# A tiled ViT layer on eight cores: image 0's patches asked for at once, token-attention exponentials in PSUM, and the odd head's scaling on ScalarE

**Trace summary.** One profiled execution on the slowest core, in us unless ns is written; L12 is line 12 of the kernel. 1 busy time (PEld: TensorE's weight loads), 2 busy tenths in 40 slices (PEclk: granted clock), 3 DMA queues, 4 the chain that ended last, 5 costly groups with the idle time before them and its releaser, 6 DMA issues.

```text
span 411.3 us, 9093 instructions; the slowest of 8 cores (406.6 to 411.3 us)
## 1 busy us (share of the span) xinstructions
PE 351.3 (85%) x3000; PEld 213.9 (52%) x3000; DVE 299.8 (73%) x843; ACT 259.9 (63%) x573; POOL 302.8 (74%) x408
## 2 busy tenths in 40 slices
PE   5678977769786999999898999999998997878875
PEld 2554744334244765454567554545574564564644
DVE  0439969578887796989996786999889974545523
ACT  2353458777865778778646866886768868433140
POOL 4381577689989799998696879978889999470500
PEclk9999989999988999999999999999999999899999
DMA  7399110957682694757736721598587557900421
GB/s 181 91 268 288 39 41 2 209 91 135 108 130 53 117 130 78 103 105 122 124 67 151 128 46 35 102 130 140 93 159 129 109 96 134 131 12 0 59 77 44
DMA packets 138030, 43.78 MB, mean 106 GB/s; under 512 B 124444, under 2 KB 136448, under 8 KB 137984
## 3 DMA queue, kind: packets, MB, share of 16 engines
q1 hardware_dynamic: 137984, 43.21, 56.5%
HBM read 12.03 MB, written 1.81 MB: 34 GB/s over the span
## 4 chain that ended last, share of the span: by engine, by line
POOL 31%; PE 16%; DVE 14%; DMA 13%; issue 10%; SPq 8%; ACT 6%; DVEq 0%; POOLq 0%; ACTq 0%
POOL parts L2576 14%; DMA probsT<-parts 8%; POOL probs L2567 6%; DMA patches<-xt 4%; DVE probs L1904 3%; PE rest L561 2%; POOL patches_l L2518 2%; POOL sw L2591 2%; PE rest L563 2%; PE rest L562 2%; SPq L400 2%; POOL sw_hl L2598 2%; DMA identb_s<-identb 2%; DVE score L1873 2%; ACT parts L1359 1%
## 5 line engine op out<-in xcount | busy, mean ns | idle before, releaser
L2576 POOL TENSOR_TENSOR parts<-probs,parts 128x441 f16<-128x441 f32 x112 | 113.2, 1039 | 15.1 <-ACT parts L1359 14.1
L1349 ACT ACTIVATE probs<-probs,nmx 128x441 f32<-128x441 f32 x112 | 72.8, 653 | 12.8 <-DVE nmx L1904 12.6
L1359 ACT ACTIVATE parts<-probs 128x441 f16<-128x441 f32 x112 | 59.2, 569 | 31.7 <-DMA probsT<-parts 21.9
L2567 POOL TENSOR_SCALAR probs<-probs,rec 128x441 f32<-128x441 f32 x112 | 69.4, 638 | 11.7 <-DVE rec L1912 11.7
L1904 DVE CUSTOM_DVE_ANT_0 probs<-scores,mask 128x441 f32<-128x441 f32 x112 | 63.8, 612 | 15.0 <-POOL parts L2576 6.2
L2518 POOL TENSOR_TENSOR patches_l<-patches,patches_h 128x768 f16<-128x768 f32 x16 | 26.4, 1660 | 17.6 <-ACT patches_h L1275 17.6
L1873 DVE MATCH_REPLACE8 score<-top,score 128x441 f32<-128x441 f32 x64 | 38.0, 602 | 0.0
L1871 DVE MAX8 top<-score 128x8 f32<-128x441 f32 x64 | 36.2, 607 | 0.3
L561 PE MATMUL front<-wtok_h,patches_h 128*128 128x256 f16 x96 | 26.9, 280 | 6.7 <-POOL patches_l L2518 6.1
L561 PE MATMUL front<-zT_h,wqkv_h 128*128 128x441 f16 x64 | 22.5, 351 | 6.5 <-DVE q_l L1783 3.3
L562 PE MATMUL front<-wtok_l,patches_h 128*128 128x256 f16 x96 | 26.9, 280 | 0.0
(11 more groups left out here) (311 smaller groups left out, 1109.6 us busy)
## 6 DMA issues: line engine op xcount, KB each, us to landing
patches<-xt SPq DMA_DIRECT2D x12, 384.0 KB, 5.4
patches<-xt SPq DMA_DIRECT2D x8, 192.0 KB, 4.0
out<-h SPq DMA_DIRECT2D x3, 384.0 KB
probsT<-wqkv SPq DMA_DIRECT2D x1, 1024.0 KB, 8.5
probsT<-parts SPq DMA_TRANSPOSE x62, 4.2
probsT<-wqkv SPq DMA_DIRECT2D x1, 512.0 KB, 9.5
probsT<-wfx SPq DMA_DIRECT2D x1, 512.0 KB, 9.2
probsT<-wxT SPq DMA_DIRECT2D x1, 512.0 KB, 10.2
```

The lines of the kernel that those rows point to most:

```text
L1349: A_(probs[probs_place(i, s)][:, j, :], probs[probs_place(i, s)][:, j, :], ACT.Exp, scale=-1.0, bias=nmx[:, n:n + 1], accum_out=den[:, n:n ...
L1359: A_(parts[s % 2][:, 0, j * NP:j * NP + TOKENS], probs[probs_place(i, s)][:, j, :], ACT.Copy).then_inc(part_high, 1)
L2567: G_.tensor_scalar(probs[probs_place(i, s)][:, j, :], probs[probs_place(i, s)][:, j, :], rec[:, n:n + 1], 1.0, ALU.mult, ALU.mult).then_in ...
L2576: G_.tensor_tensor(parts[s % 2][:, 1, own], probs[probs_place(i, s)][:, j, :], parts[s % 2][:, 0, own], ALU.subtract)\
```

**Timings so far.**

- time, median of 3 runs: 413.71 us (413.26 to 415.9)
- profiled execution: 413.74 us
- its span, slowest core: 411.3 us (cores 406.6 to 411.3)
- TensorE matmuls busy: 351.3 us, 85%
- GpSimd busy: 302.8 us, 74%
- VectorE busy: 299.8 us, 73%
- ScalarE busy: 259.9 us, 63%
- chain that ended last: GpSimd 31%, TensorE 16%, VectorE 14%, DMA 13%, issue 10%

**Task.**

```python
# x: (32, 3, 336, 336) -> 441 patches of 768 values an image, E = 256
h = patches @ W.T + b
# kNN attention: 8 heads of 64, each token sees its 32 nearest tokens of layernorm(h)
x = layernorm(h)
d2 = x2[:, :, None] + x2[:, None, :] - 2 * einsum('bnc,bmc->bnm', x, x) + big * eye(N)
adj = top 32 of -d2 in each row
dots = where(adj, einsum('bhnd,bhmd->bhnm', q, k) * SCALE, -inf)
h = h + softmax(dots) @ v @ Wout + bout
# slice (token) attention: 8 heads, 64 slices
x = layernorm(h)
slice_weights = softmax(((x @ W_x + b_x) @ W_slice + b_slice) / temp)
slice_token = einsum('bhnc,bhng->bhgc', x @ W_fx + b_fx, slice_weights)
slice_token = slice_token / (slice_weights.sum(axis=2)[..., None] + 1e-5)
attn = softmax(einsum('bhgc,bhkc->bhgk', q, k) * SCALE)      # 64 x 64 a head
h = h + einsum('bhgk,bhkc,bhng->bhnc', attn, v, slice_weights) @ W_out + b_out
```

**Modification.** The two halves of `wtok` are asked for from ScalarE's queue, each with a semaphore of its own, in place of one count over all five first constants. Image 0's four patch tiles are asked for at the start: tiles 2 and 3 go to the score buffer, which is still unused, so that the two patch places are free for image 1 as soon as image 0's first two tiles have their low parts. The scaling of a step's odd tile moves to a ScalarE copy with a scale; the even tile stays on GpSimd. Token attention's exponentials go to the free half of the PSUM bank that holds its scores. Dummy matmuls are fewer at the start and moved to a bank of another ring near the end, with more of them there. All engines' lists are reordered, as is the order in which PSUM slots are handed out.

```diff
@@ sync engine @@
-                if i * NT + t >= 2:
-                    sp.wait_ge(patch_low, i * NT + t - 1)
+                if i > 0:
+                    sp.wait_ge(patch_low, t + 1 if i == 1 and t < 2 else i * NT + t - 1)
...
             def load_first():
-                sp.dma_start(*first_consts[0]).then_inc(first_in, 16)
                 load(0, 0)
-                for t, dram in first_consts[1:]:
+                load(0, 1)
+                for t, dram in first_consts[2:]:
                     sp.dma_start(t, dram).then_inc(first_in, 16)
-                load(0, 1)
...
             load(0, 3)
             load(1, 0)
             load_qkv()
+            load(1, 1)
             load_rest()
-            load(1, 1)
@@ patches' place @@
+        early = [score[:, :, :].rearrange("p t n -> p (t n)")[:, n * KT * P:(n + 1) * KT * P]
+                 .rearrange("p (k n) -> p k n", k=KT) for n in range(2)]
+
+        def patches_of(i, t):
+
+            return early[t - 2] if i == 0 and t >= 2 else patches[t % 2][:]
@@ TensorE @@
             def tok(i, t):
-                if i == t == 0:
-                    pe.wait_ge(wtok_high, 2)
-                    keep_warm(3, front.bank("tok", 0, 0))
-                    pe.wait_ge(wtok_split, 2)
...
                 for k in range(KT):
+                    if i == t == k == 0:
+                        pe.wait_ge(wtok_high, 1)
+                        keep_warm(3, bank_)
+                    if i == t == 0 and k % (KT // 2) == 0:
+                        pe.wait_ge(wtok_split, 1 + k // (KT // 2))
@@ ScalarE @@
+            for n in range(2):
+                act.dma_start(*first_consts[n]).then_inc(wtok_in[n], 16)
...
             def setup_tok(n):
-                act.wait_ge(first_in, 16 * len(first_consts))
+                act.wait_ge(wtok_in[n], 16)
...
+            def scale_odd(i, s):
+
+                act.wait_ge(rec_ready, i * STEPS + s + 1)
+                n = 2 * probs_place(i, s) + 1
+                own = probs[probs_place(i, s)][:, 1, :]
+                A_(own, own, ACT.Copy, scale=rec[:, n:n + 1]).then_inc(odd_scaled, 1)
+
             def high_parts(i, s):
...
-                for j in range(2):
-                    act.wait_ge(scaled, i * TILES + 2 * s + j + 1)
+                for j, ready in enumerate((scaled, odd_scaled)):
+                    act.wait_ge(ready, i * STEPS + s + 1)
...
             def token_exp(i):
-                act.wait_ge(*rest.gone("s2", i, 0))
+                act.wait_ge(attn_shifted, i + 1)
+                aexp = rest.bank("s2", i, 0)[:, PAIRS * SLICES:2 * PAIRS * SLICES].rearrange("p (c k) -> p c k", c=PAIRS)
                 A_(aexp, ash, ACT.Exp, scale=SCALE).then_inc(attn_exped, 1)
...
@@ GpSimd @@
             def scale_probs(i, s):
 
                 pool.wait_ge(rec_ready, i * STEPS + s + 1)
-                for j in range(2):
-                    n = 2 * probs_place(i, s) + j
-                    G_.tensor_scalar(probs[probs_place(i, s)][:, j, :], probs[probs_place(i, s)][:, j, :], rec[:, n:n + 1], 1.0,
-                                     ALU.mult, ALU.mult).then_inc(scaled, 1)
+                n = 2 * probs_place(i, s)
+                G_.tensor_scalar(probs[probs_place(i, s)][:, 0, :], probs[probs_place(i, s)][:, 0, :], rec[:, n:n + 1], 1.0,
+                                 ALU.mult, ALU.mult).then_inc(scaled, 1)
@@ TensorE's list, one of many such moves @@
-            tok(1, 2)
-            tok(1, 3)
             scores(0, 0)
             scores(0, 1)
+            tok(1, 2)
+            scores(0, 2)
+            tok(1, 3)
```

More of the change, by code:

```diff
@@ L275, in build @@
         flat = attnT[:, :, :].rearrange("p a b -> p (a b)")
-        ash, aexp = [flat[:, n * 256:(n + 1) * 256].rearrange("p (c k) -> p c k", c=PAIRS) for n in range(2)]
+        ash = flat[:, 0:256].rearrange("p (c k) -> p c k", c=PAIRS)
         flat = probsT[:, :, :, :, :].rearrange("p a b c d -> p (a b c d)").bitcast(fp32)
@@ L310, in build @@
         setup_banks = score_banks[2:]
+        wtok_in, early_in = [[sem(f"{x}{n}") for n in range(2)] for x in ("wtok_in", "early_in")]
         first_in, qkv_in, consts_in = sem("first_in"), sem("qkv_in"), sem("consts_in")
@@ L589, in warm_up @@
             def warm_up():
-                for _ in range(4):
+                for _ in range(3):
                     mm(setup_banks[0][:, :], width_s[:], token[:, :, :], start=True, stop=True)
@@ L1016, in _ @@
             proj(0, 1)
-            proj(0, 2)
-            tok(2, 0)
-            proj(0, 3)
             scores(1, 4)
             scores(1, 5)
+            proj(0, 2)
+            proj(0, 3)
+            tok(2, 1)
             turn_z2(0, 0)
-            tok(2, 1)
+            vals(1, 1)
+            scores(1, 6)
+            tok(2, 2)
             logits(0, 0)
-            scores(1, 6)
+            tok(2, 3)
             logits(0, 1)
-            tok(2, 2)
+            qk(1, "k", 3)
+            turn_z2(0, 1)
+            turn_z(2, 0)
             fxs(0, 0)
-            fxs(0, 1)
+            vals(1, 2)
             scores(1, 7)
-            tok(2, 3)
-            turn_z2(0, 1)
-            vals(1, 2)
             vals(1, 3)
             scores(1, 8)
-            scores(1, 9)
+            fxs(0, 1)
+            turn_z(2, 1)
+            norms(2)
             logits(0, 2)
[L1038 to L1044, removed]
             gram(2, 0)
             gram(2, 1)
+            logits(0, 3)
+            scores(1, 9)
+            fxs(0, 2)
             qk(2, "q", 0)
             qk(2, "q", 1)
+            scores(1, 10)
+            fxs(0, 3)
             pv(1, 0)
-            scores(1, 10)
-            scores(1, 11)
             gram(2, 2)
@@ L1115, in _ @@
             gram(3, 1)
-            qk(3, "k", 0)
+            qk(3, "q", 0)
+            qk(3, "q", 1)
+            fxs(1, 3)
             pv(2, 0)
@@ L1274, in high_patches @@
                 take_wait()
-                A_(patches_h[t % 2][:], patches[t % 2][:], ACT.Copy).then_inc(patch_high, 1)
+                A_(patches_h[t % 2][:], patches_of(i, t), ACT.Copy).then_inc(patch_high, 1)
             def z(i, g):
@@ L1476, in _ @@
             high_patches(2, 0)
-            setup_products_out()
             exps(0, 0)
+            exps(0, 1)
+            high_q(0, 2)
+            scale_odd(0, 0)
             high_v(0, 0)
-            exps(0, 1)
-            high_v(0, 1)
+            high_parts(0, 0)
+            high_patches(2, 1)
             z(1, 0)
             z(1, 1)
-            high_q(0, 2)
+            scale_odd(0, 1)
+            high_parts(0, 1)
+            high_v(0, 1)
             high_v(0, 2)
-            high_parts(0, 0)
-            high_parts(0, 1)
-            high_k(0, 2)
             masks(0, 1)
@@ L1492, in _ @@
             exps(0, 3)
+            scale_odd(0, 2)
+            high_parts(0, 2)
+            high_k(0, 2)
+            scale_odd(0, 3)
+            high_parts(0, 3)
             high_k(0, 3)
-            high_parts(0, 2)
-            high_q(0, 3)
             high_z(1, 0)
             exps(0, 4)
-            high_parts(0, 3)
-            norms(1)
             high_z(1, 1)
             exps(0, 5)
+            scale_odd(0, 4)
             high_parts(0, 4)
+            high_k(1, 0)
+            norms(1)
+            scale_odd(0, 5)
+            high_parts(0, 5)
             exps(0, 6)
-            high_parts(0, 5)
-            high_k(1, 0)
-            high_k(1, 1)
             exps(0, 7)
+            scale_odd(0, 6)
             high_parts(0, 6)
+            high_q(0, 3)
+            scale_odd(0, 7)
+            high_q(1, 0)
+            high_parts(0, 7)
             exps(0, 8)
-            high_parts(0, 7)
             exps(0, 9)
+            scale_odd(0, 8)
+            scale_odd(0, 9)
             high_parts(0, 8)
@@ L1514, in _ @@
             high_parts(0, 9)
+            high_k(1, 1)
+            high_q(1, 1)
             exps(0, 11)
-            high_q(1, 0)
-            high_q(1, 1)
-            high_out(0, 0)
+            scale_odd(0, 10)
+            scale_odd(0, 11)
             high_parts(0, 10)
-            high_patches(2, 1)
+            exps(0, 12)
+            high_parts(0, 11)
             high_q(1, 2)
             high_q(1, 3)
-            high_out(0, 1)
-            high_parts(0, 11)
-            exps(0, 12)
@@ L1526, in _ @@
-            exps(0, 13)
-            masks(1, 0)
-            high_parts(0, 12)
-            high_parts(0, 13)
-            high_k(1, 2)
-            exps(1, 0)
-            exps(1, 1)
+            exps(0, 13)
+            high_out(0, 0)
+            scale_odd(0, 12)
+            scale_odd(0, 13)
+            high_parts(0, 12)
+            masks(1, 0)
+            high_parts(0, 13)
+            exps(1, 0)
+            high_k(1, 2)
+            exps(1, 1)
+            high_out(0, 1)
             high_out(0, 2)
+            scale_odd(1, 0)
@@ L1534, in _ @@
+            scale_odd(1, 1)
+            high_patches(2, 2)
             high_parts(1, 0)
```

(346 more changed lines are left out.)

666 lines of the change are left out of this document (329 added, 337 removed), and 12 rows, old and new, of the table FRONT_SLOTS.

**After the run.** The kernel now needs 4.4% less time.

The changed kernel takes 396.19 us (median, 395.76 to 396.96) against 414.8 us: ratio 0.9555, 95% interval 0.9512 to 0.9598, 18.6 us less. The forecast was 405.5 us, range 399 to 411. The experiments were timed later, each beside the kernel before (415.86 or 414.13 us then), so they are compared by their ratios to it; the difference of two ratios, times about 415 us, gives the microseconds. Some executions are slower on one die at a lower granted clock, and the ratios leave them out (here one of four, 416.7 us, of the kernel with the old reads and the conversion at its old place).

What follows compares the result with a forecast made beforehand. TensorE and GpSimd were taken to bind from 120 to 300 us, with TensorE idle 28 us before that. Sum: 413.7 - 5 - 2.5 - 1 = about 405 us; predicted 405.5 us, range 399 to 411.

Steps and rivals of the forecast that it cites:

- Only 12.6 us of TensorE's time is idle in the middle: From 120 to 300 us TensorE is busy 167.4 of 180 us, so only 2 to 3 us were expected back there.
- the 35.7 us: GpSimd's predicted relief over the whole kernel: 56 of its 112 scalings leave it, at 0.638 us each.
- The move priced by itself: In each step, two scalings run side by side, shortening the chain from reciprocal to transpose by some 0.6 us.
- Busy times of 267 us on GpSimd and 292 on ScalarE: Predicted whole-kernel busy times after 56 scalings move; ScalarE's copies were put at 569 ns each, about 32 us.
- The start: First 120 us: 5 of TensorE's 28 idle us taken back; first weight conversion, waiting to 10.02 us, about 2 us earlier.
- image 0's second tile: At the kernel's beginning, image 1's first patches were said to wait only for this, moving them and qkv weights several microseconds earlier.
- ScalarE in order as the way to a slower kernel: In 56 steps, waiting for VectorE's reciprocals delays PSUM evictions; 0.15 us each adds 8 us, about 417 us; slower by over 1%: 0.07.
- The end, 1 us faster: Between 300 us and the kernel's finish, 1 us was counted as gained.

**Why the prediction was right about the direction and wrong about the size.**

The main cause of the 18.6 us is the move of the odd tile's scaling off GpSimd together with the other parts of the change, above all, as far as was tested, the reordered lists of all engines; the move alone gains nothing. With the scaling put back on GpSimd and all else of the change kept, the kernel took 407.19 us against 415.86 us for the kernel before (ratio 0.9791, where the change has 0.9555): the move is worth 9.8 us in the new lists, and the rest of the change 8.7 us. With ScalarE's scaling put into the old lists, it took 417.36 us against 415.86 us: the same move costs 1.5 us there. Of the 8.7 us, reading image 0's patches at once and converting the qkv weights early give 3.9: with both undone and all else kept, the kernel took 399.58 us against 414.13 us. By subtraction, the order of the lists, the dummies, the new requests for the first weights and the PSUM move are left with 4.45 - 2.36 - 0.94 = 1.15% of the time, 4.8 us; they were not run alone, and the subtraction takes the parts as if they added up.

The steps, point by point:

- *"Only 12.6 us of TensorE's time is idle in the middle, so most of the 35.7 us cannot come back: 2 to 3 us there, 1 us behind it."* This is the step that failed. The steps of images 1 and 2 gave 4.7 + 5.7 = 10.4 us (median of the cores), 13.0 on the slowest core: from 168.1 to 155.1 us with about the same matmuls (1259 and 1264). It failed in two ways. Idle time on TensorE fell from 12.0 to 4.4 us in these two images, so 7.7 us of it came back; that only 2 to 3 would was taken without a row that says so. And the idle time was taken as a cap, which it isn't: the 13.0 us are more than all of it, as TensorE's busy time fell too, from 156.1 to 150.7 us. A busy interval in the profile is longer than the time until the next matmul can start. This stretch of TensorE's timeline before shows it:

```profile
45.54 0.35 PE L561 MATMUL front<-zT_h 128*128 128x441 f16 x1
45.73 0.35 PE L562 MATMUL front<-zT_l,zT_h 128*128 128x441 f16 x1
45.91 0.35 PE L563 MATMUL front<-zT_h,zT_l 128*128 128x441 f16 x1
```

  Each counts 0.35 us as busy, and the next starts after 0.19. A stall of up to 0.16 us behind such a matmul hides in busy time. Of the 5.3 us of busy time, four dummy matmuls that the old lists had in image 1's interval are 1.0 us, and the granted clock is at most 1.7 us: before, it stood at 0.50 (1.2 GHz) for 3.4 us of that interval, after TensorE had been busy 7.56 of 10.30 us, and in the changed kernel it is 1.00 (2.4 GHz) throughout these two images.

```profile
116.10:126.40 10.30, 7.56 (x75) 4.70 (x77) 9.01 (x27) 5.60 (x14) 8.97 (x9) 1.00 0.67 125
126.40:129.80 3.40, 3.33 (x18) 1.28 (x14) 2.06 (x7) 1.15 (x2) 3.40 (x5) 0.50 0.00 0
```

  The rest, some 2.6 us, fits such hidden stalls but was not measured one by one. The Trainium skill, page "Perfetto Trace Analysis", section "Identifying the Most-Contended Engine", says that matmul busy share is not a good measure of how near a kernel is to its limit, since matmuls are pipelined. These rows agree, though not with its reason that pipelined instructions look smaller in the trace: here each is drawn 0.35 us long where the next starts after 0.19.

- *The move priced by itself, whatever the order.* It was counted as one sum, with the lists as a side matter. The runs show an interaction. In the old lists GpSimd's free time turned into waiting: idle ahead of the low parts went from 15.1 to 40.2 us, all but 0.2 for ScalarE's high parts. With the odd tile left unscaled altogether the old lists took 412.41 us against 415.86 us, so not even a free relief pays more than 3.9 us there (0.9%), and the chain that ended last ran 41% over TensorE (16% before) and 12% over GpSimd (31% before). What held TensorE in that order was not taken apart. ScalarE's idle time ahead of the high parts does not tell the two cases apart: it is 11.5 us in the changed kernel against 31.7 before, but also 12.9 in the old lists with ScalarE scaling, which gained nothing.

- *Busy times of 267 us on GpSimd and 292 on ScalarE.* They are 269.8 and 286.7. A scaling on ScalarE was put at 569 ns after the high-part copy and takes 654, 56 x 0.654 = 36.6 us in place of 32. ScalarE's busy time rose by 26.8 us all the same: instructions that follow each other directly overlap in the profile (the first weight conversion before is drawn from 10.02 us for 0.84, and the next starts at 10.77), and the overlap counts once. That the sum came out near is partly luck. The Trainium skill, page "ScalarE: Activation LUTs", section "What ACT_TABLE_LOAD costs", gives 93 ns more for an operand that is a pointer to one value per partition. The two groups here differ by 90 ns (654 and 564).

- *The start: 5 us by 120 us, the first weight conversion about 2 us earlier.* The sum was about right (image 1's first exponential comes at 114.6 us against 119.1, 4.5 us), one mechanism was the other way round. The first weight conversion came later, at 10.8 us against 9.5 (median of the cores). The request stands at 3.92 us in ScalarE's queue where the sync engine had sent it at 0.72, and on the slowest core the two halves took 7.3 and 8.7 us to land where they took 3.2 and 5.4. Only part of that comes from the four patch tiles: with two of them asked for at the start and the weights still in ScalarE's queue, the halves took 5.5 to 7.0 us to land, and the conversion came at 10.1 us (median). The Trainium skill, page "DMA: Bandwidth & Descriptors", section "Issuing engines are not separate DMA queues", says that DMAs asked for by different engines run on the same 16 DMA engines and interleave, and that a second issuing engine saves only the time to issue. Nothing landed sooner for it here. The start's gain goes with the qkv weights, asked for at 10.55 us instead of 18.30 and converted at 22.3 instead of 29.4 (median). What lets them go is not "image 0's second tile", as the forecast read it: image 1's first tile, ahead of them in the queue, waits only for image 0's first (`t + 1` is 1), and image 1's second tile stands behind them.

- *ScalarE in order as the way to a slower kernel, 0.15 us for each of 56 steps.* A cost of this kind exists in the old lists: ScalarE's part costs 5.6 us there (ratio 1.0041 with it, 0.9907 with the tile left unscaled), 0.1 us a step. In the new lists the scaling right ahead of the high parts took 398.96 us against 414.13 us, about 4 us more than at its earlier place.

- *The end, 1 us faster* counted for the time after 300 us. The last image's steps gave 2.4 us, and from its last exponential to the end the kernel is 1.6 us slower (64.2 against 62.6). Together that is 0.8 us, near the forecast by two parts of opposite sign. Which of the moved dummies, the PSUM move and the order makes the end slower was not tried.

Open: which engine's list, or which moves in it, makes the relief pay. The lists hang together through the PSUM slots, and no run mixed old and new ones in the middle. Nor did a run take back the PSUM move of the token exponentials, which the forecast counted as nothing, or the dummies alone, so a share of theirs in the middle is not ruled out.

**What to carry to other kernels.**

When work moves to another engine in a kernel with written orders, price it together with the order: here the move gained 9.8 us in the new order and lost 1.5 us in the old one, so the freed time counts only where the order can use it, and the move tried alone can show nothing or a loss. Don't take TensorE's idle share as a cap on the gain, since matmuls 0.19 us apart are each drawn 0.35 us long, and don't take a small share of it without a row that says so; compare the time of one period with the same number of matmuls instead. And when an input is read earlier or later, look at where the in-order list of the engine that first touches it stands: taking the early reads back cost 8.2 us with the conversion left early in the list, and 3.9 us with it put late again.

**What the runs showed that was not expected.**

Undoing one part of the change (the reads of image 0's patches) made the start slower than in the kernel before, 64.1 us to the first exponential against 59.4, since the new order relies on it. And the request for the first weights from ScalarE's own queue was sent 3.2 us later than from the sync engine's. Sent then, the first half took 5.5 to 6.5 us to land behind two patch tiles and 6.1 to 7.5 us beside four, where it had taken 3.2 to 4.0 us when it was asked for first of all (all cores); the runs do not part the later request from the tiles ahead of it.
